# Masked attention with residual layer norm: a new order of TensorE, ScalarE, VectorE and GpSimd work for the last two batches

## What was changed

TensorE computes the contexts of batch 30 ahead of all six turned heads instead of between the third and the fourth. ScalarE copies all six turned heads before it writes the high parts of batch 30's contexts. GpSimd normalises batch 30 in VectorE's place, with a semaphore of its own that the store of batch 30 and VectorE's layer norm of batch 31 wait for (both batches use the same small tiles for mean and inverse deviation). VectorE moves one low part of batch 29's contexts ahead of the masking of head 1.

```diff
+TURN_BANK = (2, 3, 4, 5, 2, 3)
...
-        rstd_done = sems("rstd_done", J)
+        rstd_done, normed_late = sems("rstd_done", J), sem("normed_late")
...
-            store(n - 1, 1 - n % 2)
+            sp.wait_ge(normed_late, J)
+            sp.dma_start(out[n - 1:n].rearrange("b (j p) d -> p (b j) d", p=P), y[1 - n % 2][:]
+                         ).then_inc(stored[1 - n % 2], 16)
             for j in range(J):
-                sp.wait_ge(normed[j], B)
+
+                sp.wait_ge(normed[j], B - 1)
...
# TensorE, end
-                pe.wait_ge(ident_in, 16)
-                for h in range(3):
-                    turn_head(h, 2 + h)
 
                 pe.wait_ge(moved[1 - n % 2], moves(n - 1, 1 - n % 2))
...
                 for c in range(C):
                     late_context(c, bank_c[:, c * T:(c + 1) * T],
                                  lambda kc, h: moved_late[:, kc, :, h].rearrange("p i j b -> p j i b"), v[1 - n % 2])
-                for h in range(3, HEADS):
-                    turn_head(h, (5, 2, 3)[h - 3])
+                pe.wait_ge(ident_in, 16)
+                for h in range(HEADS):
+                    turn_head(h, TURN_BANK[h])
...
# ScalarE, end
-                for h in range(3):
-                    head_out(h, 2 + h)
+                for h in range(HEADS):
+                    head_out(h, TURN_BANK[h])
                 for part in range(2):
                     ctx_high(n - 1, part)
-                for h in range(3, HEADS):
-                    head_out(h, (5, 2, 3)[h - 3])
...
# VectorE, end
                 mask_scores(B, 0, par)
+                ctx_low(n - 2, 0)
                 mask_scores(B, 1, par)
-                ctx_low(n - 2, 0)
...
                 for j in range(J):
-                    normalise(n - 1, j, old)
-                for j in range(J):
                     add_resid(n, j, par)
+
+                    dve.wait_ge(normed_late, j + 1)
                     layer_norm(n, j, par)
...
# GpSimd
+            def normalise_late(n, j, par):
+                pool.wait_ge(rstd_done[j], n + 1)
+                pool.tensor_scalar(y[par][:, j, :], y[par][:, j, :], mean_var[:, j, 0:1], rstd[:, j:j + 1],
+                                   ALU.subtract, ALU.mult).then_inc(normed_late, 1)
...
-            for m in (n - 1, n):
-                for j in range(J):
-                    inv_std(m, j)
+            for j in range(J):
+                inv_std(n - 1, j)
+                normalise_late(n - 1, j, 1 - n % 2)
+            for j in range(J):
+                inv_std(n, j)
```

## What the kernel has to compute

```python
def reference(x, adj, Wq, bq, Wk, bk, Wv, bv, Wf, bf):   # x [32, 256, 384] f32, adj [32, 256, 256] bool
    q, k, v = _heads(x @ Wq + bq), _heads(x @ Wk + bk), _heads(x @ Wv + bv)      # 6 heads of 64
    scores = jnp.einsum('bhqd,bhkd->bhqk', q, k) / np.sqrt(64)
    bias = jnp.where(adj, 0.0, -9e15)[:, None]
    probs = jax.nn.softmax(scores + bias, axis=-1)
    ctx = jnp.einsum('bhqk,bhkd->bhqd', probs, v)
    ctx = ctx.transpose(0, 2, 1, 3).reshape(32, 256, 384)
    y = x + ctx @ Wf + bf
    m, var = y.mean(-1, keepdims=True), y.var(-1, keepdims=True)
    return (y - m) / jnp.sqrt(var + 1e-5)
```

## Baseline

| what | value |
|---|---|
| median of three runs | 595.14 us (594.97 to 595.25) |
| profiled execution | 594.85 us, span 592.8 us |
| busy share PE, DVE, ACT, POOL | 99%, 78%, 70%, 79% |
| contexts of batch 31 on PE (L423, bank_s) | 577.24 us, 2.74 us long |
| output products of batch 30 on PE, start | 579.98 us |
| output products of batch 31 on PE, start | 583.16 us |
| low parts of batch 30's contexts on DVE (L634, the three last) | 575.84 us, 1.27 us long |
| normalisation of batch 29 on DVE (L667, two) | 577.02 us, 3.23 us long |
| low parts of batch 31's contexts on DVE (L735, three) | 580.17 us, 1.26 us long |
| bias addition on POOL (L798, two) | 576.32 us, 3.72 us long |
| normalisation of batch 30 on DVE (L667) | 584.84 us and 585.75 us, 0.47 us each |
| POOL's division, 128x512 (L804) | mean 1042 ns |
| last normalisation on DVE (L667) | 589.99 us, 0.48 us long |

### Profiler output for the unedited kernel

How to read it: one execution, slowest core, us unless ns; L and a number is a source line. 1 busy time by engine, 2 the same in 40 slices (tenths; PEclk the granted TensorE clock), 3 DMA queues, 4 the chain that set the end, 5 groups by cost and what they waited for, 6 DMA issues and landing times.

```text
span 592.8 us, 15244 instructions
## 1 busy us (share of the span) xinstructions
PE 584.1 (99%) x4843; PEld 534.9 (90%) x4843; DVE 460.6 (78%) x1607; ACT 416.6 (70%) x1261; POOL 470.3 (79%) x419
## 2 busy tenths in 40 slices
PE   9999999999999999999999999999999999999995
PEld 8989988899888999888999888999888998889974
DVE  5668887788877787877788877788777878777887
ACT  6887866668766678766678666687666787666780
POOL 0889877887778888778987778977788887789773
PEclk9999999999999999999999999999999999999998
DMA  8246456666566565555565566665655655555662
GB/s 263 68 133 166 116 152 158 170 170 151 146 160 158 158 180 139 151 157 157 157 177 143 148 157 158 168 152 144 162 157 157 177 142 147 147 163 140 164 184 80
DMA packets 69975, 91.56 MB, mean 154 GB/s; under 512 B 10304, under 2 KB 65856, under 8 KB 69952
## 3 DMA queue, kind: packets, MB, share of 16 engines
q1 hardware_dynamic: 69952, 91.27, 58.5%
HBM read 29.89 MB, written 12.58 MB: 72 GB/s over the span
## 4 chain that ended last, share of the span: by engine, by line
PE 97%; DVE 2%; DMA 1%; issue 0%; POOL 0%; POOLq 0%; SPq 0%
PE bank_s L270 68%; PE bank_c L337 14%; PE bank_s L321 13%; PE bank_c L270 1%; DMA xT_raw<-xT_dram 1%; PE bank_s L416 0%; PE bank_c L423 0%; PE bank_s L423 0%; DVE stats L658 0%; DVE y L653 0%; DVE probs L622 0%; POOL rstd L810 0%; DVE xT_lo L675 0%; DVE ctx_lo L634 0%; POOLq L37 0%
## 5 line engine op out<-in xcount | busy, mean ns | idle before, releaser
L804 POOL TENSOR_TENSOR probs<-probs,inv 128x512 f32<-128x512 f32 x192 | 196.0, 1042 | 88.0 <-DVE inv L629 87.9
L477 ACT ACTIVATE probs<-probs,least 128x256 f32<-128x256 f32 x384 | 190.5, 499 | 6.7 <-DVE least L622 6.5
L622 DVE CUSTOM_DVE_ANT_0 probs<-bank_s,mask 128x256 f32<-128x256 f32 x384 | 140.8, 417 | 46.6 <-PE bank_s L321 46.6
L642 DVE STREAM_TRANSPOSE blocks<-probs 128x512 f32<-128x512 f32 x186 | 129.7, 702 | 28.3 <-POOL probs L804 28.3
L516 ACT COPY v<-bank_s 128x384 f32<-128x384 f32 x62 | 26.8, 483 | 147.1 <-PE bank_c L337 146.3
L816 POOL TENSOR_TENSOR qk_lo<-qk,qk_hi 128x512 fp32r<-128x512 f32 x93 | 124.6, 1353 | 0.3 <-ACT qk_hi L500 0.2
L337 PE MATMUL bank_c<-probsT,v 128*64 128x256 f32 x720 | 84.3, 383 | 0.0
L270 PE MATMUL bank_s<-xT_hi,wq_hi 128*128 128x256 f32 x288 | 83.5, 291 | 0.0
L270 PE MATMUL bank_s<-xT_hi,wk_hi 128*128 128x256 f32 x288 | 80.7, 280 | 0.0
L270 PE MATMUL bank_s<-xT_lo,wq_hi 128*128 128x256 f32 x288 | 80.1, 279 | 0.3 <-DVE xT_lo L675 0.3
L270 PE MATMUL bank_s<-xT_hi,wk_lo 128*128 128x256 f32 x288 | 80.4, 279 | 0.0
(11 more groups left out here) (76 smaller groups left out, 1455.9 us busy)
## 6 DMA issues: line engine op xcount, KB each, us to landing
probsT<-blocks SPq DMA_DIRECT2D x480, 96.0 KB, 2.1
xT_raw<-xT_dram SPq DMA_DIRECT2D x32, 384.0 KB, 3.2
resid<-x_dram SPq DMA_DIRECT2D x32, 384.0 KB, 4.7
out_dram<-y SPq DMA_DIRECT2D x31, 384.0 KB, 5.1
adj_in<-adj_dram SPq DMA_DIRECT2D x32, 64.0 KB, 2.8
blocks<-blocks SPq DMA_DIRECT2D x16, 96.0 KB, 2.2
wq_raw<-wq_dram SPq DMA_DIRECT2D x3, 192.0 KB, 4.2
wk_raw<-wk_dram SPq DMA_DIRECT2D x3, 192.0 KB, 4.1
```

The costliest lines, as they stand in the source:

```text
L477: e = act.activation(probs[:, h, j, :], probs[:, h, j, :], ACT.Exp, bias=least[:, h, j:j + 1], scale=-1.0, accum_out=total[:, h, j:j + 1])
L622: m = dve.tensor_tensor_reduce(probs[:, h, j, :], bank_s[h][:, j * T:(j + 1) * T], mask[par][:, j, :], -SCALE, LEAST_START, ALU.add, ALU.m ...
L642: t = dve.transpose(blocks[par][:, :, :, h].rearrange("p k r j b -> p j (k r) b"), probs[:, h].rearrange("p j (m a) -> p j m a", a=BLOCK))
L804: pool.tensor_tensor(probs[:, h], probs[:, h], inv[:, h, :].unsqueeze(2).to_broadcast((P, J, T)), ALU.mult).then_inc(probs_done[h], 1)
```

## Measured

The kernel needs nearly the same time, 0.15% more.

The changed kernel takes 595.97 us (median of 19 runs, 595.30 to 598.30), the kernel before 595.14 us (19 runs, 594.62 to 595.64). The ratio is 1.0015, 95% interval 1.0009 to 1.0022: slower by 0.15%, clear of noise. The profiled execution of the changed kernel took 595.97 us, with a span of 593.9 us against 592.8.

The account below looks back on a forecast made before the run. A TensorE stream bounds the kernel until 565 us; the change acts on the last 25 us. 595.14 us plus 0.2 for the last batch's later start and 0.2 for the store gives 595.5 us, range 594.6 to 596.4.

Parts of the forecast that it names:

- TensorE would idle about 0.7 us for the moves: TensorE, free at 571.70 us, waits for batch 30's last move, landing at 572.4, with all six turned heads behind the contexts.
- ScalarE's high parts would start at 578.95, and VectorE's first addition of batch 30 would fall from 581.80 to about 583.2: ScalarE copies six turned heads first, so high parts start 4.0 us later than 574.97; low parts are done at 581.1.
- VectorE's normalisation of batch 29 would take 0.8 us there, though it took 3.23 us before: On VectorE, after low parts done at 581.1 us: normalising the batch before takes 0.8 us, then the last low parts 1.26.
- The last batch could start at 586.3: On VectorE, batch 30's two row tiles take 3.12 us; batch 31's first addition then starts 0.2 us later than before.
- GpSimd's two normalisations would take 0.8 us each and end before VectorE needs them: Batch 30's normalisations on GpSimd, estimated at 0.8 us each from its 1.04 us for 512 columns, do not delay VectorE.
- The late store of batch 30 would cost 0.2 us: Batch 30's store leaves about 2 us later, close to the last stores, for which 0.2 us is added.

## Review

### Why the prediction was right, and where it was not

The forecast was no change that matters, a little slower: 595.5 us, with 594.6 to 596.4. It came out at 595.97 us against 595.14, 0.83 slower where 0.4 was forecast. (A "turned head" is a head of batch 31's probabilities transposed on TensorE; the "moves" are the 16 DMA transfers that put batch 30's probabilities in their places; "contexts" are probabilities times values; the high and low parts of the contexts are what the output products read.)

The main cause: with the new order of TensorE and ScalarE VectorE's first addition of batch 30 comes later, by 1.03 us counted from the first scores of batch 31, and everything to the end follows from that addition. Largest in it, in the profiled execution, is TensorE's wait of 0.61 us for the last move of batch 30's probabilities, which three turned heads had covered before; 0.27 us are the high and low parts that ScalarE's six copies held up, and 0.15 us are not of the order but of VectorE's early low part of batch 29, which delays the products of batch 29. With the old order put back and the normalisation left on GpSimd the kernel took 595.22 us; with the normalisation put back on VectorE and the new order left, 596.27 us; with two of the six heads turned ahead of the contexts again, 595.30 us. That the order costs is thus shown by the times; how the cost splits is read from single executions, and the wait varied among them. In the trace with the normalisation put back on VectorE there was none, and the addition came only 0.37 us late; the rest of that trace's 1.2 us was a late start, there already at 62 us.

- **TensorE would idle about 0.7 us for the moves.** Right. The last one landed at 572.63 us (forecast 572.4), and TensorE waited 0.61 us.
- **ScalarE's high parts would start at 578.95, and VectorE's first addition of batch 30 would fall from 581.80 to about 583.2.** Right: 578.98 and 583.05. The path was the one forecast, over low parts, normalisation of batch 29 and low parts of batch 31.
- **VectorE's normalisation of batch 29 would take 0.8 us there, though it took 3.23 us before.** Right: 0.86 us. Before, it ran beside GpSimd's addition of the bias (576.32 to 580.04 us); in the changed kernel that addition was over at 580.25, before it began at 581.10. When ScalarE's high parts were put first, it fell beside GpSimd's addition again and took 3.95 us. The Trainium skill, "SBUF — State Buffer", section "Who interferes with whom", states that a VectorE instruction in a 2-port mode and a GpSimd instruction contend for a shared pair of ports, and that whoever issues first holds it for the whole instruction while the other is blocked. The traces agree in that the second normalisation ended 0.2 us behind GpSimd's second addition both times (580.25 against 580.04 us, 581.40 against 581.18), while alone each took 0.47 us; that these normalisations ran in that mode no run here shows.
- **The last batch could start at 586.3.** Nearly right: 586.02. From batch 30's first addition to batch 31's it took 2.97 us instead of 4.34, a gain of 1.37 us, since no normalisation lies between them on VectorE.
- **GpSimd's two normalisations would take 0.8 us each and end before VectorE needs them.** This step failed. The 0.8 was scaled from its division of 512 columns in 1.04 us, another operation. The normalisation of 384 columns, subtraction and multiplication with values from small tiles, took 1.65 us, twice as much. VectorE's work beside it did not stretch it: it was 1.65 us both times here, with VectorE idle for 0.44 us of one and 0.85 us of the other, and 1.65 us both times with separate tiles, where VectorE worked beside nearly all of it. VectorE then stood idle 0.44 and 0.85 us ahead of the statistics of batch 31, because these share the tiles of mean and deviation with the normalisation. From the start of the last batch's addition to the end of the last normalisation it took 5.56 us (586.02 to 591.58) instead of 4.33, so 1.23 of the 1.37 us gained were given back. With separate tiles for batch 30's mean and deviation the two waits vanished, the stretch from batch 30's first addition to the end shrank from 8.53 to 7.82 us, and the kernel took 594.93 us. The Trainium skill, "GPSIMD Engine Reference", section "Engine selection", says of elementwise add, multiply and maximum on GpSimd that "1-input is roughly line-rate". Here an instruction with one tensor as input took 1.65 us on GpSimd against 0.48 on VectorE, which does not agree, and the measurement decides.
- **The late store of batch 30 would cost 0.2 us.** It did not: from the end of the last normalisation to the end of the span it was 2.3 us before and after, though that store left at 589.30 us instead of 586.26.
- **The early low part of batch 29.** The forecast gave it no term. TensorE starts its product 0.57 us earlier, counted from the first scores (567.95 - 565.11 against 568.30 - 564.89), but needs the third low part at its seventh matmul. VectorE starts that one at 4.06 us instead of 3.94 after the first scores, so the products end no earlier, even 0.15 us later.

So the sum, 0.2 us for a later start of the last batch and 0.2 us for the store, left out what the two normalisations on GpSimd cost behind that start, as each was taken 0.85 us too short. Measured in the two traces, the last batch's start came 0.12 us earlier (586.02 against 586.14), the stretch behind it took 1.23 us more, and the store cost nothing: 1.1 us, as the spans have it. The path up to the first addition was right. That the time fell into the range although 1.23 us were missed is in part luck, as the other two terms were too large by 0.5 us together.

### What to carry to other kernels

Work that looks like an interruption ahead of a wait may be what hides that wait: before moving it behind, read when the transfer lands, and leave in front just enough to cover it. When work moves to an idle engine to shorten a chain, count that engine's whole chain up to the last instruction of the kernel, with a duration of the same operation and not of a neighbour, and look at the small tiles that both engines share. Here, in the traces, the moved work gave 0.14 us at most as long as mean and deviation had one tile for both batches, and 0.7 us more once they had two.

### What the runs showed that was not expected

- GpSimd's `tensor_scalar` with two operations and two values per partition took 1.65 us for 128x384 (4.3 ns a column). Its `tensor_tensor` took 1.06 us for 128x512 in the same trace (2.1 ns a column), with a small tile as second operand, and 1.83 us for 128x768 with two large ones (2.4 ns a column). Reading one large tensor instead of two did not make it faster. VectorE's same `tensor_scalar` took 0.48 us.
- The wait for the moves was not fixed. With the contexts first it was 0.61, 0.53, 0.29 and 0 us in four traces, each of another kernel. The moves' last issue began between 570.1 and 571.2 us, while the first scores of batch 31 started between 565.1 and 565.9, and the two did not shift together. Why they do not was not tested.
- Two of the seven profiled executions (normalisation back on VectorE; ScalarE's high parts first) started late: the scores that began at 61.1 to 61.4 us in the other five began at 62.07 and 62.19 us. Nothing that the change or the experiments edit in the instructions runs before that. What sets it is open.
